# Relative attention: the row sums of the last two heads inverted in PSUM in place of two trips through DRAM

### What does this kernel compute?

```python
B, S, D, H, R = (2, 2048, 1024, 16, 64)
idx = jnp.arange(s)
dist = jnp.clip(idx[None, :] - idx[:, None], -R, R) + R
pe_k = rel_emb_k[dist]
pe_v = rel_emb_v[dist]
...
score = jnp.einsum('bhqd,bhkd->bhqk', q, k) + jnp.einsum('bhqd,qkd->bhqk', q, pe_k)
attn = jax.nn.softmax(score, axis=-1)
ctx = jnp.einsum('bhqk,bhkd->bhqd', attn, v) + jnp.einsum('bhqk,qkd->bhqd', attn, pe_v)
ctx = jnp.transpose(ctx, (0, 2, 1, 3)).reshape(b, s, d)
return ctx @ W_out + b_out
```

### What does the change do?

Heads 14 and 15 no longer go through `invert` and `normalise`. For each of their eight blocks TensorE multiplies a 2x128 selector with the rows Z and L of the block that were copied to SBUF. The product puts Z on 64 partitions and L on the other 64 of a whole PSUM bank. The bank is that of the block's own context, which block g+2 uses next. VectorE inverts the 64 rows of Z in PSUM (64x512), adds L times d to the context and multiplies by the inverse. The first value product of block g waits until block g-2 is done. The selector is written into rows 64 and 65 of the float32 identity. The loop of VectorE ends two steps after the last block in place of eight.

```diff
+    NI = NH - 2
...
+        zsel = c.identf
...
+        zps = [pb[:, 0:512], pb[:, 512:1024]]
...
-                    if h >= 1:
+                    if 1 <= h <= NI:
                         invert(h - 1)
-                invert(NH - 1)
...
+                def spread_sums(g):
+
+                    h, qb = g // NQB, g % NQB
+                    q.wait_ge(c_ev, g + 1)
+                    q.matmul(zps[g % 2], zsel[64:66, :], ctxU[h % 2][64:66, blk(qb)], start=True, stop=True).then_inc(z_mm)
...
                     if prev:
                         rel_transposes(g - 1)
+                    if NQB * NI <= g - 2 < NG:
+                        spread_sums(g - 2)
                     if on:
                         unit_scores(g, 4)
...
                     if on:
                         unit_scores(g, 8)
+                        if g - 2 >= NQB * NI:
+                            q.wait_ge(f_done, g - 2 - NQB * NI + 1)
                         av_unit(g, 0)
...
+                def finish(g):
+
+                    h, qb = g // NQB, g % NQB
+                    u = ctxU[h % 2][0:64, blk(qb)]
+                    q.wait_ge(z_mm, g - NQB * NI + 1)
+                    q.drain()
+                    q.reciprocal(out=zps[g % 2][0:64, :], in_=zps[g % 2][0:64, :])
+                    q.scalar_tensor_tensor(out=u, in0=zps[g % 2][64:128, :], scalar=pvZ[64:128, 0:1], in1=u, op0=OP.mult, op1=OP.add)
+                    q.drain()
+                    q.tensor_tensor(out=hb[h // 2][64 * (h % 2):64 * (h % 2) + 64, blk(qb)], in0=u, in1=zps[g % 2][0:64, :], op=OP.mult).then_inc(f_done)
...
+                q.memset(zsel[64:66, :], 0.0)
+                q.drain()
+                q.memset(zsel[64:66, 64:128], 1.0)
+                q.drain()
+                q.memset(zsel[64:65, 64:128], 0.0)
+                q.memset(zsel[64:65, 0:64], 1.0)
...
-                for g in range(NG + 8):
+                for g in range(NG + 2):
...
-                    if g >= 6 and g % NQB == 2 and (g - 6) // NQB < NH:
+                    if g >= 6 and g % NQB == 2 and (g - 6) // NQB < NI:
                         invert((g - 6) // NQB)
-                    if g >= 8:
+                    if 8 <= g < 8 + NQB * NI:
                         normalise((g - 8) // NQB, g % NQB)
+                    if NQB * NI <= g - 2 < NG:
+                        finish(g - 2)
```

More of the change, by code:

```diff
@@ L833, in stage_rel_heads @@
     o_done = c.sem("h_odone")
+    z_mm = c.sem("h_zmm")
+    f_done = c.sem("h_fdone")
+    NI = NH - 2
     QRE, E, scm = dram["sc_qre"], dram["sc_e"], dram["sc_mqs"]
```

### Where does the old version spend its time?

How to read it: one execution, slowest core, us unless ns; L and a number is a source line. 1 busy time by engine, 2 the same in 40 slices (tenths; PEclk the granted TensorE clock), 3 DMA queues, 4 the chain that set the end, 5 groups by cost and what they waited for, 6 DMA issues and landing times. The chain is left out here.

```text
span 3276.2 us, 46128 instructions; the slowest of 8 cores (3257.2 to 3276.2 us)
## 1 busy us (share of the span) xinstructions
PE 2793.5 (85%) x14219; PEld 1255.5 (38%) x14219; DVE 1551.2 (47%) x2683; ACT 1520.8 (46%) x2023; POOL 620.5 (19%) x717
## 2 busy tenths in 40 slices
PE   6982969978888888947788879999978797899999
PEld 3431423334444444423233334444432343344443
DVE  4887853444555555546446751111136477211114
ACT  2873764247777777736336641110024476211104
POOL 3000220001111011104540122212037011532200
PEclk9996989979999999878895669999989756899999
DMA  5233372145666666549206662223030266433322
GB/s 152 49 55 119 65 169 101 53 121 160 170 167 165 169 163 175 145 100 245 56 15 101 121 121 40 39 39 52 1 65 1 51 124 122 80 83 75 57 38 103
DMA packets 446757, 321.50 MB, mean 98 GB/s; under 512 B 291377, under 2 KB 406858, under 8 KB 443674
## 3 DMA queue, kind: packets, MB, share of 16 engines
q1 hardware_dynamic: 393488, 210.37, 25.5%
q0 software_dynamic: 50272, 107.83, 17.8%
q10 hardware_dynamic: 2762, 0.34, 0.1%
HBM read 229.49 MB, written 86.57 MB: 96 GB/s over the span
## 5 line engine op out<-in xcount | busy, mean ns | idle before, releaser
L1143 ACT ACTIVATE xb<-pm 128x1024 bf16<-128x1024 f32 x512 | 504.9, 1022 | 99.3 <-PE pm L1003 60.7
L2002 ACT ACTIVATE l_Pb<-u,R 128x640 bf16<-128x640 f32 (+4 forms) x256 | 186.6, 755 | 133.1 <-DVE R L1926 86.3
L1926 DVE CUSTOM_DVE_ANT_0 u<-pm,l_cn 128x640 f32<-128x640 f32 (+4 forms) x256 | 186.7, 738 | 91.7 <-PE pm L1857 62.6
L1003 PE MATMUL pm<-R 65*128 65x512 bf16 (+3 forms) x640 | 188.8, 355 | 30.8 <-ACT Pn L1138 23.8
L2151 PE MATMUL pm<-xb,l_w1b 128*128 128x512 bf16 x648 | 168.0, 382 | 24.3 <-PEq L1809 24.3
L1001 PE MATMUL pm<-R 65*128 65x512 bf16 (+3 forms) x576 | 176.5, 368 | 10.8 <-ACT Pn L1138 7.5
L2158 PE MATMUL pb<-xb,l_w1b 128*128 128x512 bf16 x672 | 173.5, 381 | 0.0
L2158 PE MATMUL pb<-u,l_w1b 128*128 128x512 bf16 x672 | 172.5, 379 | 0.0
L2151 PE MATMUL pm<-u,l_w1b 128*128 128x512 bf16 x648 | 168.1, 382 | 0.0
L1857 PE MATMUL pm<-hb 64*128 64x512 bf16 (+3 forms) x448 | 151.3, 422 | 19.2 <-DVE R L1926 16.9
L2214 DVE SCALAR_TENSOR_TENSOR hb<-pb,l_b1c,hb 128x2048 bf16<-128x2048 f32 x16 | 37.6, 2351 | 183.4 <-PE pb L2158 183.4
(11 more groups left out here) (358 smaller groups left out, 5469.0 us busy)
## 6 DMA issues: line engine op xcount, KB each, us to landing
sc_qre<-qst SPq DMA_DIRECT2D x128, 256.0 KB, 3.1
X<-sc_qre SPq DMA_DIRECT2D x64, 512.0 KB, 4.7
l_w1b<-l1f_w POOLq DMA_DIRECT2D x42, 512.0 KB, 5.2
X<-x SPq DMA_DIRECT2D x32, 512.0 KB, 17.2
sc_e<-Pn SPq DMA_DIRECT2D x64, 256.0 KB, 2.9
X<-sc_zi POOLq DMA_DIRECT2D x32, 512.0 KB, 6.3
Pr<-sc_e SPq DMA_DIRECT2D x64, 128.0 KB, 3.3
sc_y<-X POOLq DMA_DIRECT2D x16, 512.0 KB, 4.7
```

The source lines that it names most:

```text
L1003: m = q.matmul(o[:, left:512], KL[h % 2][:, 128 * kt:128 * (kt + 1)], Qs[h % 2][:, q0 + left:q0 + 512], start=True, stop=True)
L1143: q.activation(out=a_tile(g, 2 * u, 0, 1024), in_=SB[n % 2], func=AF.Exp).then_inc(p_exp)
L1926: q.tensor_tensor_reduce(out=sb[n % NSB][:, 0:w], in0=S[n % 2][:, 0:w], in1=cn[:, 640 - w:640], scale=1.0, scalar=1e30, op0=OP.add, op1=OP ...
L2002: q.activation(out=Pb[n % NPB][:, 0:w], in_=sb[n % NSB][:, 0:w], func=AF.Exp, scale=-1.0, bias=mn[:, n % 4:n % 4 + 1]).then_inc(p_exp)
```

### What were the times without the change?

| | us |
|---|---|
| median of 3 runs | 3476.82 |
| lowest and highest of them | 3302.26, 3552.93 |
| the profiled execution | 3277.8 |
| span of its slowest core | 3276.2 |
| PE busy in it | 2793.5 (85%) |
| DVE busy in it | 1551.2 (47%) |
| ACT busy in it | 1520.8 (46%) |

### Did it help?

The edit cost 1.6% of the run time.

The changed kernel is slower: 1.0161 of the time before, with a 95% interval of 1.0116 to 1.0205, which at 3277 us is about 53 us (38 to 67). The profiled execution of the changed kernel took 3330.1 us.

A forecast was written before the change was run, and what follows sets the result against it. Two stretches were to decide: the stage's end, giving back about 14 us, and steps 58 to 63, losing 40 us. The net 26 us (0.8%) on the median before, 3476.82, made 3503 us; range 3280 to 3570 us.

The forecast's parts named there:

- The end gives back about 14 us: At the stage's end, two VectorE finishes in a row replace the trip through DRAM, ending near 1453.9 instead of 1467.48.
- A reciprocal over 512 columns takes 3.9 us: In VectorE's finish: 234 ns over 16 columns and 353 ns over 32, carried on at 7.4 ns per further column.
- The six steps lose 40 us: Steps 58 to 63: 36 us from late value products, about 1 us each for spreading products, less a few us.
- the product that spreads the sums: On TensorE in steps 58 to 63: waits for the copy out of PSUM, adding about 1 us each.
- The finish was put at 6 us a step: Steps 58 to 63: finish stands last in VectorE's step, so the first value product starts near 1421.3 instead of 1415.26.
- Both TensorE and VectorE's bias add wait for the finish: Steps 58 to 63: value product and next bias add wait; next scores queue behind the product, so ScalarE starves too.
- It ends not slower if the long reciprocal takes 0.7 us: Condition: a 2.1 us finish costs six steps about 17 us, the end gives back about 20; time about 3474 us.
- It passes 2% slower only if each step loses 14 us: Condition on the six steps for over 2% slower; chance of that outcome 0.11.
- The level of 3503 us: Whole kernel's forecast time: the median before, 3476.82 us, plus the net loss of 26 us.

### Why was the prediction wrong in size?

The main cause of the slowdown: the new finishing of the last two heads holds TensorE in each of six steps, first at an early product and then at a bank that the finish still owns, and this costs 72.1 us, while the end of the stage gives back 14.2 us. Both numbers come from one comparison. With the six finishes inside the loop left out, the stretch from the first of these steps to the stage's end took 85.7 us; with them 157.8 us; before the change 99.9 us.

- *The end gives back about 14 us.* Right: 14.2 us. From the last copy to the last pass of VectorE the stage needed 26.0 us with the trip through DRAM and 9.9 us with two finishes in a row; a little of that gain goes to a longer last step.
- *A reciprocal over 512 columns takes 3.9 us, a finish (the reciprocal and two short passes of VectorE) 5.3 us.* Near: 3.36 us and 4.9 us. The line through the two short forms (234 ns for 16 columns, 353 ns for 32) was too steep, 7.4 ns a column where the long one gives 6.3. The Trainium skill, in VectorE: DVE Perf Modes, under Walkthrough: the 8-slice pipeline in each mode, says that the reciprocal is an iterative division with a repeat count of 8. The trace shows how slow it is, not how it is done: a copy of the same 64x512 values in its place took 0.69 us.
- *The six steps lose 40 us.* This is the step that failed: the right mechanism at little more than half its size, 72.1 us, or 12 us a step.
- *In that sum the product that spreads the sums, which waits for the copy out of PSUM, was put at about 1 us a step, 6 us in all, with no row to rest on.* It was worth 26.2 us: that much went when only the product was moved behind the last scores, where TensorE waits anyway. In the step from block 62 to block 63 the direct hold was 2.5 us, with a wait of 1.34 us for two copies on VectorE and 1.09 us for the product itself, which is float32 over 512 columns where a bfloat16 product of that width takes 0.38 us. The Trainium skill, in FP8 and Floating Point Precision, under TensorE Precision Notes, has true float32 as four passes through the array. The trace is in keeping with that: a second bfloat16 product behind the first adds 0.21 us (0.59 us for a pair), and 0.38 us and three times 0.21 us make 1.0 us, an estimate by that page's four passes, beside the 1.09 us. In steps where the clock was already at half, the product took 2.0 us.
- *The finish was put at 6 us a step, 36 us, less a few that waits of the step would take back.* With the product moved, 45.9 us stay for the six finishes (72.1 less 26.2). One wait was taken back as forecast, that of 3.9 to 6.2 us for a load in the step from block 61. Against the kernel without finishes in the loop that step lost 4.8 us, the steps from blocks 58, 59, 60 and 62 lost 11.6 to 16.2 us. The length of a finish was not the reason, for it came out shorter than forecast. With the product moved and the long reciprocals replaced by copies, the six steps still lost 29.0 us (109.7 less 4.9 for the end, against 85.7 less 9.9), 4.8 us each, to finishes of three passes of 0.7 us. What the forecast had no term for is the slower TensorE behind each wait. In the step from block 62 its wait for the bank was 6.8 us, and the products from there to the next bias add took 3.72 us in place of 2.18 us. The granted clock over the steps was 0.56 to 0.74, where before it was 1.00 in three of five; TensorE fell back to the 1.2 GHz level after its waits (a pair of products of 512 columns took 1.03 us in place of 0.59 us). With thirty products of no use put into TensorE's wait, the next bias add followed the finish's end after 2.9 us in place of 4.1 us. That run was at a lower clock on all cores, so how much of the 45.9 us the half rate makes up stays open.
- *Both TensorE and VectorE's bias add wait for the finish.* Right for TensorE. In the changed kernel the bias add waits longer than VectorE's own queue makes it: when the finish is done, VectorE is idle for another 4.1 us until TensorE's scores arrive. With VectorE doing the same passes off the bank and TensorE free of both holds, the stretch was 110.7 us. So TensorE's holds are worth 47.1 us, and without them the bias add queued behind the finish would still cost 25.0 us (110.7 less 85.7), 4 us in each of six steps.
- *It ends not slower if the long reciprocal takes 0.7 us.* That way was not open even under its own condition. With the reciprocal replaced by a copy of 0.69 us the stretch was still 135.9 us, 36 us above that before; with the late product as well it was 109.7 us, still 9.8 us above it. The end came out as that sum had it, 19.5 us back in place of 20 (14.2 us, and 5.3 us from the two copies there); the six steps lost 55.5 us in place of 17, or 29.0 us with the late product.
- *It passes 2% slower only if each step loses 14 us.* The steps lost 12 us each. The ratio of 1.016 lies below 2%, but its interval reaches 1.0205, so these runs do not settle that side.
- *The level of 3503 us* stood on a median of three runs of the kernel before, 3476.82 us; over six runs it is 3336.18 us. The difference that was forecast, 26 us, is what the measured 53 us (38 to 67) has to be held against. That the median of 3348.60 us lies in the stated 3280 to 3570 us shows little, since that range is as wide as the spread of the runs before.

### What carries over to other kernels?

The trip through DRAM runs eight steps behind, and here its cost showed behind the last block; that is the place to replace it. The finishes behind the last block were worth 14 us, and the same code in the six steps ahead of it cost 72. When work moves from DMA queues into engines that run in order, add up, for each engine, what stands behind the new instruction in its queue: a product that waits for a copy holds all later scores, and a result put into the bank of the next but one block holds TensorE for as long as the slowest pass that reads it. A wait of that kind has to be priced with the slower products that follow it (3.72 us in place of 2.18 us in the step from block 62), and a product whose result is not needed at once belongs at the spot where its engine waits anyway.

### What did the runs show of the hardware?

A reciprocal of 64x512 float32 took 3.36 us in PSUM and 3.35 us in SBUF, against 0.69 us for a copy in PSUM and 0.75 us for a pass with two operations, so its cost lies in the operation and not in where its operand is. A float32 product of only two rows and 512 columns took 1.09 us at the full clock and 2.04 us at half, where a bfloat16 product of the same width with 128 rows took 0.38 us: having only two rows did not make it cheap.
